# Another arrangement of the expert part of a two-layer gated transformer kernel

## What was changed

The mean squares, the normalisation and the transposes of the second feed-forward part's input go tile by tile, and the Gelu products too: 1,024 experts of one tile at a time, all in the PSUM tensor `summed`, read by one ScalarE instruction. The transposes of expert_down come later in the second layer's lead-in, in place of 18 warm-up matmuls. The PSUM slots of the units are dealt out anew; unit 12 is built by GpSimd, unit 9 stays with GpSimd, unit 8 is masked by ScalarE and GpSimd as units 0 and 1 are, and units 12 and 9 are the ones selected in halves at the end. Unit 15 is compared from `work`. The order of pair sums, copies, selections and sums is another on every engine. The second tile's maxima on VectorE move behind the first selection.

```diff
-POOL_UNITS = (0, 1, 8, 9, 10, 11)
-MASKED = (0, 1)
-
-
-LAST_HALVES = ((14, 0), (15, 0), (14, 1), (15, 1))
-SELECTS = tuple((u, 0) for u in (2, 3, 4, 5, 6, 7, 12, 13, 8, 9, 10, 11)) + LAST_HALVES
-SUM_ORDER = ((2, 3, 4, 5, 6, 7, 0, 1), (12, 13, 8, 9, 10, 11, 14, 15))
+POOL_UNITS = (0, 1, 8, 9, 10, 11, 12)
+MASKED = (0, 1, 8)
+
+
+LAST_HALVES = ((12, 0), (9, 0), (12, 1), (9, 1))
+SELECTS = tuple((u, 0) for u in (2, 3, 4, 5, 6, 7, 13, 15, 14, 10, 11)) + LAST_HALVES
+SUM_ORDER = ((2, 3, 4, 5, 6, 7, 0, 1), (13, 15, 14, 10, 8, 11, 12, 9))
...
-        turned_split = [flat_summed.bitcast(BF16), ring[0][:].bitcast(BF16)]
-        slots = {u: (work[:], ring[1][:], ring[0][:])[i % 3] for i, u in enumerate(range(2, 8))}
-        slots.update({12: ring[1][:], 13: ring[0][:], 14: ring[1][:], 15: ring[0][:]})
-        unit_banks = [flat_summed[:, 0:512], flat_summed[:, 512:1024], bank[0], bank[1]]
+        turned_split = [ring[0][:].bitcast(BF16), ring[1][:, 512:NE].bitcast(BF16)]
+        slots = {2: work[:], 3: ring[0][:], 4: work[:], 5: ring[1][:], 6: ring[0][:], 7: work[:],
+                 13: ring[0][:], 14: ring[1][:], 15: work[:]}
...
-            def normalise():
-
-                pool.wait_ge(rstd_ready, T + 3)
-                tt(xhat[:], xs[:], mv[:, :, 0:1].broadcast_to([P, T, P]), ALU.subtract).then_inc(xn_centred, 1)
-                pool.wait_ge(xn_centred, 1)
-                tt(xhat[:], xhat[:], rstd[:].unsqueeze(2).broadcast_to([P, T, P]), ALU.mult).then_inc(xhat_ready, 1)
+            def normalise(t):
+
+                pool.wait_ge(rstd_ready, T + t + 3)
+                tt(xhat[:, t, :], xs[:, t, :], mv[:, t, 0:1].broadcast_to([P, P]), ALU.subtract).then_inc(xn_centred, 1)
+                pool.wait_ge(xn_centred, t + 1)
+                tt(xhat[:, t, :], xhat[:, t, :], rstd[:, t:t + 1].broadcast_to([P, P]), ALU.mult).then_inc(xhat_ready, 1)
...
             def masked(u):
 
                 n = MASKED.index(u)
                 pool.wait_ge(mask_ready, n + 1)
-                tt(weight[:, u, :], weight[:, u, :], mask[:, n, :], ALU.mult).then_inc(pool_selected, 1)
-
+                tt(weight[:, u, :], weight[:, u, :], mask[:, n % 2, :], ALU.mult).then_inc(pool_selected, 1)
+
+            rstd_of_tile(1, 0)
+            normalise(0)
             candidates(0)
-            rstd_of(3)
-            normalise()
+            rstd_of_tile(1, 1)
+            normalise(1)
             tail_candidates(0)
             pairs(0)
             pairs(1)
             pool.wait_ge(sim_ready, SIM_PARTS[1][0])
             pairs(8)
-            pairs(9)
             candidates(1)
             gate_scale()
+            pairs(9)
             pairs(10)
+            pairs(11)
+            tail_candidates(1)
             masked(0)
-            tail_candidates(1)
             masked(1)
-            pairs(11)
+            pairs(12)
+            masked(8)
...
             pe.wait_ge(wqT_ready, 1)
-            turn_down(0)
             pe.wait_ge(keysT_ready, 1)
-            keep_warm(5, bank[1][:, 0:P])
+            keep_warm(12, bank[1][:, 0:P])
             pe.wait_ge(hqT_ready, 1)
             pe.wait_ge(w_mean_ready, 2)
             gate_and_up(0)
             pe.wait_ge(wqT_ready, 2)
             gate_and_up(1)
-
-            turn_down(1)
             fold_keys(0)
             fold_keys(1)
             turn_ternary(bank[1], 2)
             fold_keys(2)
-            keep_warm(18, spare_fold)
+            turn_down(0)
+            turn_down(1)
             turn_hidden(0)
...
-            def turn_xn():
-                pe.wait_ge(xhat_ready, 2)
-                for t in range(T):
-                    last = turn(turned_xn[:, t * P:(t + 1) * P], xhat[:, t, :], ident[:])
-                last.then_inc(xn_turned, 1)
-
-            def hidden_units(n):
-
-                if n == 0:
-                    pe.wait_ge(xnT_ready, 1)
-                for k in range(2):
-                    c = 2 * n + k
-                    last = mm(unit_banks[n][:, k * SEQ:(k + 1) * SEQ], downT[:, c * P:(c + 1) * P], xnT[:],
-                              start=True, stop=True)
+            def turn_xn(t):
+                pe.wait_ge(xhat_ready, t + 2)
+                turn(turned_xn[:, t * P:(t + 1) * P], xhat[:, t, :], ident[:]).then_inc(xn_turned, 1)
+
+            def hidden_units(t, j):
+
+                pe.wait_ge(xnT_ready, t + 1)
+                if t == 1:
+                    pe.wait_ge(hidden_ready, 1)
+                for c in range(j * EC // 2, (j + 1) * EC // 2):
+                    last = mm(summed[:, c, :], downT[:, c * P:(c + 1) * P], xnT[:, t * P:(t + 1) * P], start=True,
+                              stop=True)
                 last.then_inc(hidden_mm, 1)
...
-            keep_warm(8, spare_value)
+            keep_warm(8, spare_sum)
             turn_xs(1, 1)
+            turn_xn(0)
             less(0, sim_hm[:, 0, :, 1, :], mid_ready, low_mm)
-            keep_warm(5, spare_value)
+            keep_warm(4, spare_sum)
             pe.wait_ge(xsT_ready, T + 2)
             mm(second_sim, xsT[:, 1, P:2 * P], w_sim[:], start=True, stop=True).then_inc(sim_mm, 1)
+            hidden_units(0, 0)
             turn_split(0)
-            keep_warm(14, spare_value)
+            hidden_units(0, 1)
             less(1, sim_hm[:, 1, :, 0, :], sim_hi_ready, rest_mm)
-            turn_xn()
             pe.wait_ge(pick_const, 3)
             pe.wait_ge(up_in, 16)
-            keep_warm(6, ring[0][:, 0:P])
+            turn_xn(1)
             pairs(2)
+            pairs(3)
+            hidden_units(1, 0)
             less(1, sim_hm[:, 1, :, 1, :], mid_ready, low_mm)
-            hidden_units(0)
-            hidden_units(1)
-            turn_split(1)
-            pairs(3)
-            pe.wait_ge(splitT_ready, 2)
+            hidden_units(1, 1)
+            pe.wait_ge(selected, chosen(2))
             pairs(4)
-            pe.wait_ge(selected, chosen(2))
+            pe.wait_ge(lo_ready, 2)
             pairs(5)
             pe.wait_ge(hidden_ready, 2)
             sum_head(2)
             pe.wait_ge(selected, chosen(3))
             pairs(6)
-            sum_head(3)
             pe.wait_ge(selected, chosen(4))
             pairs(7)
+            sum_head(3)
+            pe.wait_ge(selected, chosen(5))
+            turn_split(1)
             sum_head(4)
             sum_head(5)
-            hidden_units(2)
-            hidden_units(3)
+            pe.wait_ge(selected, chosen(6))
+            pairs(13)
+            pe.wait_ge(splitT_ready, 2)
+            pairs(14)
+            pe.wait_ge(selected, chosen(7))
+            pairs(15)
             sum_head(6)
-            pairs(12)
             sum_head(7)
-            pairs(13)
             sum_head(0)
             sum_head(1)
-            sum_head(12)
-            pairs(14)
+            pe.wait_ge(selected, chosen(15))
             sum_head(13)
-            pairs(15)
-            sum_head(8)
-            sum_head(9)
+            sum_head(15)
+            sum_head(14)
             project_out(0)
             sum_head(10)
+            sum_head(8)
             sum_head(11)
...
-            turned_down(0)
             act.wait_ge(adeq_ready, 2)
             for t in range(T):
                 silu_of(t)
-            turned_down(1)
             ternary(2, bank[1])
             load_table(ACT.Exp)
             act.wait_ge(hh_turned, 1)
             nc.scalar.activation(flat(hhT[:, 0]), ring[0][:, 0:512], ACT.Identity,
                                  bias=minus_round[:, 0:1]).then_inc(hhT_ready, 1)
+            turned_down(0)
+            turned_down(1)
...
-            def hidden_units(n):
-                act.wait_ge(hidden_mm, n + 1)
-                nc.scalar.activation(hidden[:, 2 * n:2 * n + 2, :].rearrange("p c t -> p (c t)"), unit_banks[n],
-                                     ACT.Gelu).then_inc(hidden_ready, 1)
+            def hidden_units(t):
+                act.wait_ge(hidden_mm, 2 * t + 2)
+                nc.scalar.activation(hidden[:, :, t * P:(t + 1) * P], summed[:], ACT.Gelu).then_inc(hidden_ready, 1)
...
             def above_of(u):
 
                 n = MASKED.index(u)
+                t, h = divmod(u, HEADS)
                 act.wait_ge(pool_pairs, POOL_UNITS.index(u) + 1)
-                act.wait_ge(minus_theta_ready, 1)
-                nc.scalar.activation(mask[:, n, :], weight[:, u, :], ACT.Relu,
-                                     bias=minus_theta[:, u:u + 1]).then_inc(mask_above, 1)
+                act.wait_ge(minus_theta_ready, t + 1)
+                if n >= 2:
+                    act.wait_ge(pool_selected, n - 1)
+                nc.scalar.activation(mask[:, n % 2, :], weight[:, u, :], ACT.Relu,
+                                     bias=minus_theta[:, t, h:h + 1]).then_inc(mask_above, 1)
 
             def sign_of(u):
                 n = MASKED.index(u)
                 act.wait_ge(mask_above, n + 1)
```

(87 more changed lines are left out.)

## The program it belongs to

```python
q = (x_norm @ wq).reshape(B, T, HEADS, 2, DIM_KEY)
sim = jnp.einsum('bthpd,hkpd->pbthk', q, keys)
s1, i1 = jax.lax.top_k(sim[0], K)
s2, i2 = jax.lax.top_k(sim[1], K)
all_idx = (i1[..., :, None] * NUM_KEYS + i2[..., None, :]).reshape(B, T, HEADS, K * K)
all_scores = (s1[..., :, None] + s2[..., None, :]).reshape(B, T, HEADS, K * K)
final_scores, pk = jax.lax.top_k(all_scores, K)
final_idx = jnp.take_along_axis(all_idx, pk, axis=-1)
wd = expert_down[final_idx]
wu = expert_up[final_idx]
hidden = jnp.einsum('btd,bthkd->bthk', x_norm, wd)
hidden = jax.nn.gelu(hidden, approximate=False)
hidden = hidden * jax.nn.relu(final_scores)
out = jnp.einsum('bthk,bthkd->btd', hidden, wu)
```

## The kernel as it stood

| | us |
|---|---|
| median of 2 runs | 81.81 (81.77 to 81.86) |
| the profiled execution's own time | 81.71 |
| its span on the slowest core | 79.2 |
| busy: TensorE, VectorE, ScalarE, GpSimd | 69.1, 60.8, 44.3, 29.6 |
| ScalarE's first copy of downT: start, length | 20.45, 0.60 |
| first Silu: start | 21.26 |
| last matmul of the second product with expert_up: end | 76.93 |
| granted TensorE clock on the eight cores | 0.999 to 1.000 of full speed |

### Profiler output for the unedited kernel

The page is one execution under the profiler, slowest core; times in us unless marked ns, Lnnn a source line. Parts: engine busy times, 40 slices in busy tenths (PEclk is TensorE's granted clock), DMA queues, the critical chain, the costliest instruction groups (busy, mean ns, idle before and its releaser), DMA issues.

```text
span 79.2 us, 1980 instructions; the slowest of 8 cores (78.6 to 79.3 us)
## 1 busy us (share of the span) xinstructions
PE 69.1 (87%) x551; PEld 56.2 (71%) x551; DVE 60.8 (77%) x279; ACT 44.3 (56%) x82; POOL 29.6 (37%) x44
## 2 busy tenths in 40 slices
PE   1999899899998998986893998999999499999970
PEld 1989688696697884665771672779877377999760
DVE  1463648888878886664899988997999899989840
ACT  0705546699689226457569879967999205500000
POOL 4525400060000021200299999996099950000000
DMA  0668998992000000000000000000000000001001
GB/s 0 197 159 203 249 197 249 351 263 65 4 0 0 8 0 0 0 4 0 0 0 0 12 4 0 0 0 0 0 0 8 0 0 0 0 0 37 0 0 33
DMA packets 5408, 4.05 MB, mean 51 GB/s; under 512 B 277, under 2 KB 5014, under 8 KB 5398
## 3 DMA queue, kind: packets, MB, share of 16 engines
q1 hardware_dynamic: 5110, 3.80, 17.8%
q10 hardware_dynamic: 288, 0.13, 0.6%
HBM read 3.80 MB, written 0.13 MB: 50 GB/s over the span
## 4 chain that ended last, share of the span: by engine, by line
PE 58%; issue 12%; DVE 9%; POOL 9%; ACT 7%; DVEq 1%; ACTq 0%; POOLq 0%
PE work L700 10%; PE summed L420 6%; POOL weight L394 4%; PE summed L700 4%; PE ring L684 3%; PE ring L687 3%; PE summed L729 2%; PE ring L714 2%; PE summed L714 2%; PE work L507 2%; DVE top L1304 2%; PE ring L522 2%; PE work L420 2%; ACT mask L989 1%; PE ring L640 1%
## 5 line engine op out<-in xcount | busy, mean ns | idle before, releaser
L793 ACT ACTIVATE weight<-ring 128x1024 f32<-128x1024 f32 x8 | 8.1, 1026 | 6.0 <-PE ring L687 6.0
L378 POOL TENSOR_TENSOR weight<-sim 128x1024 f32<-128x1024 f32 x6 | 11.4, 1915 | 0.0
L1368 DVE SCALAR_TENSOR_TENSOR weight<-ring,theta,weight 128x1024 f32<-128x1024 f32 (+1 forms) x10 | 10.3, 1067 | 1.1 <-ACT weight L793 0.9
L700 PE MATMUL summed<-ident,weight 128*128 128x128 f32 x64 | 8.2, 273 | 1.1 <-POOL weight L394 1.1
L700 PEld LDWEIGHTS summed<-ident,weight 128*128 128x128 f32 x64 | 7.3, 141 | 2.4 <-issue 1.3
L700 PE MATMUL work<-ident,weight 128*128 128x128 f32 x64 | 8.0, 274 | 0.1
L700 PEld LDWEIGHTS work<-ident,weight 128*128 128x128 f32 x64 | 7.1, 141 | 1.1 <-issue 0.7
L420 PE MATMUL summed<-warm_in 128*128 128x128 bf16 x51 | 5.7, 291 | 1.6 <-DVE warm_in L1037 1.6
L420 PEld LDWEIGHTS summed<-warm_in 128*128 128x128 bf16 x51 | 5.2, 137 | 1.9 <-issue 1.6
L797 ACT ACT_TABLE_LOAD x4 | 5.1, 1283 | 2.2 <-DVE warm_in L1037 2.1
L329 POOL TENSOR_TENSOR rstd<-var_eps,mhalf 128x1 f32<-128x1 f32 x2 | 1.2, 602 | 13.1 <-DVE var_eps L1085 13.1
(11 more groups left out here) (235 smaller groups left out, 174.2 us busy)
## 6 DMA issues: line engine op xcount, KB each, us to landing
wq_in<-in_L_ffn_wq SPq DMA_DIRECT2D x2, 512.0 KB, 8.4
down_in<-in_L_ffn_expert_down SPq DMA_DIRECT2D x1, 512.0 KB, 10.3
up<-in_L_ffn_expert_up SPq DMA_DIRECT2D x1, 512.0 KB, 10.8
ffn_in<-in_L_ffn_w_gate SPq DMA_DIRECT2D x1, 256.0 KB, 5.3
ffn_in<-in_L_ffn_w_up SPq DMA_DIRECT2D x1, 256.0 KB, 6.1
ffn_in<-in_L_ffn_w_down SPq DMA_DIRECT2D x1, 256.0 KB, 4.7
keys_in<-in_L_ffn_keys SPq DMA_DIRECT2D x1, 256.0 KB, 5.4
xin<-in_x SPq DMA_DIRECT2D x1, 128.0 KB, 2.9
```

The source lines that it names most:

```text
L378: tt(weight[:, u, :].rearrange("p (i j) -> p i j", j=NK), half[:, 0, :].unsqueeze(2).broadcast_to([P, NK, NK]), half[:, 1, :].unsqueeze(1) ...
L700: last = mm(sums[t][:, c, :], weight[:, u, c * P:(c + 1) * P], ident[:], start=(at == 0 and c % 4 == 0), stop=(at == HEADS - 1 and c % 4 = ...
L793: cp = lambda o, i: nc.scalar.activation(o, i, ACT.Copy)
L1368: stt(w[:, cols], source[:, cols], theta[:, t, h:h + 1], w[:, cols], ALU.is_ge, ALU.mult).then_inc(selected, 1)
```

## On the chip

The kernel now needs 3.4% less time.

| | before | after |
|---|---|---|
| median of the executions, us | 81.83 (10 runs) | 79.27 (11 runs) |
| ratio after to before, 95% interval | | 0.966 (0.962 to 0.970) |
| profiled execution: own time, span of the slowest core | 81.71, 79.2 | 79.24, 77.7 |
| median span of the cores with TensorE at full clock | 78.9 | 76.3 |
| median span of the slowest core | 79.3 (1 execution) | 77.75 (12 executions) |

A forecast was written before the change was run, and what follows sets the result against it. The prediction took TensorE to bound the end, its last stretch starting after GpSimd's second masked product at about 62.4 us and lasting 12.5 us, to 74.9, 2.0 us earlier: 81.8 - 2.0 = 79.8 us, range 78.6 to 81.4.

The forecast's parts named there:

- First tile: VectorE's idle times, 0.9 us: Expert part, up to the second threshold: VectorE's work stays the same, only its small idle times are saved, 0.9 us.
- GpSimd sets the other start, 62.4 us: Second masked product on GpSimd, sole release of the first tile's last sum, ends at about 62.4 instead of 62.73 us.
- TensorE's last stretch, 12.5 us: After that product: 14.2 us of TensorE work, 1.7 already done, unfilled 0.5 us wait for unit 15; 12.5 us, to 74.9.
- VectorE has more room: End of expert part: VectorE saves 0.9 us and one selection of about 1.25 us, so TensorE bounds the end.
- The strongest other side, 84.1 us by GpSimd: GpSimd's extra unit sum, 1.9 us, and masked product, 2.4 us, wholly on the path: 84.1 us; slower by over 2%: 0.07.

## Afterwards

### Why the prediction was right, and where its steps missed

It gave 79.8 us, with a range of 78.6 to 81.4, and faster by over 2% as the likeliest; the measured 79.27 us is 0.5 below the middle. Its 2.0 us stand for the expert part, which gained 2.2. That the whole came out so near is partly luck: of three terms that it did not have, 0.3 to 0.4, 0.9 and -0.9 us, the last two cancel.

**The main cause.** The stretch from the expert part's first maxima to the last matmul fell from 40.04 to 37.83 us on a core at full clock. 1.44 of these 2.2 us lie ahead of the second tile's threshold, where VectorE's idle time fell from 2.23 to 1.28 us since ScalarE's copies are ready when it wants them; 0.77 lie behind it, in TensorE's last stretch. The first part hangs on the order of the lists: with only the second tile's maxima put back ahead of the first round the threshold came at 26.31 us after the first maxima instead of 24.03, with only the first tile's Gelu-input products put back behind unit 2's pair sums at 26.14, both later than the 25.47 of the kernel before. Each loses more than the 1.44 us gained there, so their shares don't add up; the last stretch kept its 13.8 us in both. In the kernel before, moving the maxima alone made it slower, 82.38 against 81.77 us on the same chip, and VectorE waited 1.40 us for a small ScalarE copy that the change moves forward too.

**First tile: VectorE's idle times, 0.9 us.** The forecast had the second threshold 0.9 us earlier, from idle time alone. The step held for the idle time, which fell by 0.95 us. What failed is its premise that VectorE's work stays the same: VectorE was busy for 22.75 instead of 23.24 us in the stretch, and this 0.49 us makes up the 1.44. 0.13 us of it belongs to the first tile's mean square, which now runs ahead of the first maxima; the rest is spread over many rows, and its cause is not shown. That only idle time counts was the right reading: the first round started 2.19 us earlier, counted from the first maxima, and 1.44 were left at the second threshold.

**GpSimd sets the other start, 62.4 us.** The forecast had GpSimd's second masked product end at 62.4 us instead of 62.73 and TensorE's last stretch begin there. Mis-sized: the second masked product ended at 61.19 us on a core that reached its first maxima 0.87 us earlier; counted from these it came 0.67 us earlier, and not 0.3. Before, the second tile's tail candidates stood between the two products, at 59.75, and took 0.62 us; now they run at 55.89 and the two products stand back to back from 56.48. It was also not this product that released the second tile's sums: they started at 63.04, after VectorE had compared unit 15.

**TensorE's last stretch, 12.5 us.** The size is right, 12.64 us from the end of the masked product, but not by the working. The forecast took 1.7 us of matmuls off the 14.2 us before and named a wait of 0.5 us for unit 15; but 14.2 less 1.7 is 12.5 without this wait, and with it the sum is 13.0, and the forecast 80.3 us. The wait came, with 0.64 us. Its room was made by shorter stalls elsewhere: before, the last 32 transposes took 4.03 us, with TensorE waiting in between, and after it the last 40 took 4.53 us, a rate at which 32 take 3.6.

**VectorE has more room.** The forecast held that TensorE and not VectorE bounds the end. Right: with unit 8 given back to VectorE, one selection more of about 1.25 us, the last matmul came only 0.25 us later.

**What the sum left out.** First, the lead-in. The copy of downT, in the front table at 20.45, and the transposes that it copies no longer stand ahead of the first Silu; from ScalarE's last copy of wqT to this Silu it took 2.3 to 2.7 us before and 1.9 to 2.1 after, which gives 0.3 us on most cores, and cores' spans 0.4 us beyond the expert part's 2.2. Second, TensorE's clock: the forecast took it as full throughout, as on every core of the profiled execution before, but on some cores it falls to 1.2 GHz after the pauses at 60 to 63 us, where 24 transposes then take 4.48 us instead of 2.81. Executions without such a core took 78.36 us, the median is 79.27: 0.9 us of the gain is given back. Third, the execution's time less the span of its slowest core fell from 2.41 to 1.5 us, another 0.9 us, which lies outside all that a core's trace shows; its cause stays open. With fillers in TensorE's pauses it was 2.4 us again.

**The strongest other side, 84.1 us by GpSimd.** This was that one more pair sum and one more masked product on GpSimd stand on the path whole. It did not come about: the extra masked product ended at 66.14 us, and TensorE took up unit 8 only after 67.5.

### What to carry to other kernels

When three engines feed each other in fixed lists, price a move by the waits of the engine that is never free long, and check the lists of the others for it: one reordering alone can cost time where the set of them gains. Look at which buffer an early result frees; here the first selection mattered since it released a PSUM slot. Pauses of TensorE that cost little by themselves can be followed by a fall of its clock on some cores: here pauses of 1.3 and 0.65 us were, on 2 of 8 cores of the traced execution. And compare the span of the slowest core with the execution's time: a part of a gain, here 0.9 us, can lie outside the spans.

### What the runs showed of the hardware

- The clock differs between cores that run the same instructions at nearly the same times: in one execution cores 1 and 2 fell to 0.50 in the window of 64 to 66 us and cores 0, 3 and 4 to 7 did not, though all had paused 1.3 and 0.65 us before. With a longer pause more cores had a lower clock: with one of 2.65 us at 46.7 to 49.3 us, 21 of 32 core spans, against 16 of 96 without it, though the two kernels did not run side by side.
- A fall can come early as well: in three traced executions one core had a clock of 0.50 to 0.75 in windows between 12 and 16 us, while the weights were still arriving, and reached its first maxima 1.2 to 2.2 us after the other cores.
- GpSimd's product of two 128x1024 f32 tiles took 2.37 us, VectorE's product of the same shape with one operand in PSUM 1.22 us. The Trainium skill, "GPSIMD Engine Reference", section 4.1, has GpSimd about twice as slow with two inputs; this trace agrees, 1.9 times, with the one operand in PSUM as a difference.
